# Measurement weight sums made during the first output projection, post bias on VectorE, all last roots ahead of the gelus, last queries evicted in halves, encoder transposes reordered

**Trace summary.** How to read it: one execution, slowest core, us unless ns; L and a number is a source line. 1 busy time by engine, 2 the same in 40 slices (tenths; PEclk the granted TensorE clock), 3 DMA queues, 4 the chain that set the end, 5 groups by cost and what they waited for, 6 DMA issues and landing times.

```text
span 695.3 us, 10503 instructions
## 1 busy us (share of the span) xinstructions
PE 667.4 (96%) x4424; PEld 560.4 (81%) x4424; DVE 441.5 (64%) x614; ACT 264.4 (38%) x369; POOL 137.5 (20%) x94
## 2 busy tenths in 40 slices
PE   7899999999999999999899989999999999999994
PEld 6588887887887878778888878888888888899861
DVE  4963343454113374756680469986999899699876
ACT  3551020211225465554652242534244363323435
POOL 1532031123216858554320000000000000000000
PEclk9999999999999999999999999999999999999998
DMA  7456326572013218692125992096018304880001
GB/s 273 161 221 225 122 121 234 206 267 81 1 63 120 62 67 210 147 218 90 57 76 235 265 377 84 17 342 246 0 54 304 127 1 133 304 335 1 1 1 61
DMA packets 20991, 102.70 MB, mean 148 GB/s; under 512 B 2496, under 2 KB 2752, under 8 KB 14032
## 3 DMA queue, kind: packets, MB, share of 16 engines
q1 hardware_dynamic: 17472, 89.95, 38.3%
q10 hardware_dynamic: 3472, 12.08, 4.4%
HBM read 79.98 MB, written 22.04 MB: 147 GB/s over the span
## 4 chain that ended last, share of the span: by engine, by line
PE 81%; DVE 8%; POOL 4%; ACT 2%; issue 2%; DMA 1%; SPq 0%; ACTq 0%; DVEq 0%
PE bank L634 46%; PE bank L827 24%; PE bank L850 6%; PE bank L765 3%; POOL sq L1541 2%; POOL sq L1538 2%; DVE R L1208 1%; DMA ring<-in_wv 1%; DVE R L1351 1%; DVE R L1170 1%; DVE R_split L1355 1%; PE bank L711 1%; DVE R L1286 0%; PE bank L859 0%; PE bank L867 0%
## 5 line engine op out<-in xcount | busy, mean ns | idle before, releaser
L634 PE MATMUL bank<-R_split 128*128 128x512 f32 x1136 | 273.2, 392 | 1.3 <-DVE R_split L1355 1.0
L634 PEld LDWEIGHTS bank<-R_split 128*128 128x128 f32 x1136 | 213.4, 189 | 48.4 <-issue 2.8
L827 PE MATMUL bank<-R 128*128 128x256 f32 x768 | 168.7, 382 | 2.4 <-issue 2.4
L827 PEld LDWEIGHTS bank<-R 128*128 128x128 f32 x768 | 146.5, 192 | 22.8 <-issue 2.8
L634 PE MATMUL bank<-R_split,ring_split 128*128 128x512 f32 x400 | 103.3, 392 | 0.0
L634 PEld LDWEIGHTS bank<-R_split,ring_split 128*128 128x128 f32 x400 | 74.9, 188 | 15.8 <-issue 0.2
L1518 POOL TENSOR_TENSOR R_split<-ring,R_split 128x1024 fp32r<-128x1024 f32 x17 | 43.5, 2585 | 121.0 <-ACT R_split L897 106.7
L1271 DVE COPY R<-bank 128x512 f32<-128x512 f32 x16 | 11.1, 692 | 62.0 <-PE bank L634 59.7
L850 PE MATMUL bank<-R,ring 128*128 128x128 f32 x384 | 43.4, 275 | 0.8 <-ACT R L1097 0.8
L850 PEld LDWEIGHTS bank<-R,ring 128*128 128x128 f32 x384 | 43.2, 192 | 1.1 <-issue 1.0
L953 ACT ACTIVATE R<-bank 128x512 f32<-128x512 f32 x16 | 9.6, 598 | 79.2 <-PE bank L634 73.1
(11 more groups left out here) (147 smaller groups left out, 751.6 us busy)
## 6 DMA issues: line engine op xcount, KB each, us to landing
R<-weight_sums SPq DMA_DIRECT2D x23, 1024.0 KB, 6.0
R<-in_wint SPq DMA_DIRECT2D x21, 1024.0 KB, 6.0
weight_sums<-R SPq DMA_DIRECT2D x20, 512.0 KB, 3.2
values<-R ACTq DMA_DIRECT2D x16, 512.0 KB, 2.6
R<-values SPq DMA_DIRECT2D x8, 1024.0 KB, 14.7
ring<-in_wv SPq DMA_DIRECT2D x2, 1024.0 KB, 6.6
ring<-in_w2i SPq DMA_DIRECT2D x2, 1024.0 KB, 7.2
ring<-in_wk SPq DMA_DIRECT2D x2, 1024.0 KB, 7.0
```

The costliest lines, as they stand in the source:

```text
L634: mm = pe.matmul(dst, lhs[x], rhs[y], start=start and n == 0, stop=stop and n == 2)
L827: mm = pe.matmul(bank(key)[:, n * EC:(n + 1) * EC], A[:, q, k, at:at + P], wp_[place][:, n, k, :], start=k == 0 and n == 0, stop=k == KD - ...
```

**Starting point.**

- time, median of 3 runs: 697.53 us (696.59 to 697.78)
- the profiled execution: time, span: 697.11 us, 695.3 us
- TensorE (PE) busy: 667.4 us, 96% of the span
- VectorE (DVE), ScalarE (ACT), GpSimd (POOL) busy: 441.5, 264.4, 137.5 us
- mean granted clock of TensorE: 0.99 of full speed
- first output projection (L634), on the chain: 360.2 to 382.2 us
- first two quarter tiles of the interaction (L827): 382.2 to 402.9 us
- last measurement (L850): 657.6 to 668.5 us
- post products with their bias (L867, L871): 668.4 to 685.7 us
- the bias product of one block (L871, two records): 0.86 us (671.81 to 672.67, the next block's start)
- encoder transposes 0 to 2; the fourth; the next product (L634): end 30.0 us; start 32.2; start 32.8
- GpSimd's splits of the weights that `Mv(1, 0)` reads: end 31.4 us
- VectorE, 512 columns from PSUM with a scalar; 256 columns: 0.75 us; 0.42 us
- DMA traffic from 374 to 381 us; from 382 us on: 5 GB/s or less; 205 to 437 GB/s

**Reference program.**

```python
sr, si = enc(er_*), enc(ei_*)                 # gelu(layernorm(x @ W1.T + b1)) @ W2.T + b2, (B, N, D)
q, k, v = complex pairs s @ W.T + b           # real parts from sr, imaginary from si
ar, ai = q . k per head                       # four einsums over the slots
w = softmax(sqrt(ar**2 + ai**2 + 1e-8) * 64**-0.5)
attn_r, attn_i = (w @ v) @ Wo.T + bo
R = attn_r @ int_Wr[n] - attn_i @ int_Wi[n];  I = attn_r @ int_Wi[n] + attn_i @ int_Wr[n]
f = cos(phase between slots i and j) * strength
sup_r, sup_i = sum_ij f * R_j, sum_ij f * I_j
norm = sqrt(sum(sup_r**2 + sup_i**2) + 1e-8);  sup_r, sup_i = sup_r / norm, sup_i / norm
mr = sup_r @ meas_Mr.T - sup_i @ meas_Mi.T;   mi = sup_r @ meas_Mi.T + sup_i @ meas_Mr.T
amp = sqrt(mr**2 + mi**2)
out = gelu(layernorm(amp @ post_W.T + post_b) * post_g + post_be)
```

**Modification.**

1. Units 8 and 9 (sums of the measurement's weights) are loaded right behind the first four interaction weights, into two places of R1 that the values leave free, and are added and stored during the first output projection. Before, unit 8 was loaded once that projection had ended and unit 9 once unit 8 had been added. VectorE's wait for their stores moves to the first `inter` tile.
2. The post bias and the 1/norm factor: one VectorE instruction reads the post bank, multiplies by `rnorm` and adds the bias row into SBUF; the statistics and the normalisation read that. The diagonal matrices (`diag`, ScalarE) and their product in TensorE go; the bank is free once that instruction has run.
3. The order of the last steps: `square(3)` on ScalarE comes before the first post statistics; all four roots of the post statistics come before the first gelu; SyncE issues the output stores in place of ScalarE.
4. The last query tile that VectorE evicts for each head pair is evicted in two halves, and the score begins at the first.
5. `encT(3)` goes behind `Mv(1, 0)`, and VectorE makes the low parts of `Mv(0, 0)` ahead of `hn` of row block 3.

```diff
 def front():
-    steps = [("enc",), ("Mv", 0, 0), ("Mv", 0, 1), ("zv",), ("encT",), ("Mv", 1, 0), ("Mv", 1, 1), ("V", 0)]
+    steps = [("enc",), ("Mv", 0, 0), ("Mv", 0, 1), ("zv",), ("encT", 0, 1, 2), ("Mv", 1, 0), ("encT", 3), ("Mv", 1, 1), ("V", 0)]
     for n in (2, 3):
...
               ("meas", 2), ("evac", 2), ("super", u + 1), ("supT", u + 1), ("form", last, 0), ("form", last, 1), ("square", 0), ("square", 1), ("amp", 0), ("combine", 2),
-              ("amp", 1), ("square", 2), ("meas", last), ("moments", u + 1), ("norm", last), *(("diag", b) for b in range(BT)), ("amp", 2)]
-    steps += [("evac", last), ("post", 0), ("pos", 0), ("square", last), ("post", 1), ("norml", 0), ("amp", last), ("pos", 1), ("out", 0), ("post", 2),
-              ("norml", 1), ("pos", 2), ("norml", 2)]
-    return steps + [("post", last), ("out", 1), ("out", 2), ("pos", last), ("norml", last), ("out", last)]
+              ("amp", 1), ("square", 2), ("meas", last), ("amp", 2)]
+    steps += [("evac", last), ("post", 0), ("moments", u + 1), ("square", last), ("norm", last), ("pos", 0), ("post", 1), ("amp", last), ("norml", 0),
+              ("pos", 1), ("norml", 1), ("post", 2), ("pos", 2)]
+    return steps + [("post", last), ("pos", last), ("norml", 2), ("out", 0), ("out", 1), ("out", 2), ("norml", last), ("out", last)]
 def projections(bt):
...
     if s == "encT":
-        return [(("encT", b), "gelu_ready", 4) for b in range(BT)]
+        return [(("encT", b), "gelu_ready", 4) for b in a]
     if s == "Mv":
...
         c, t, part = a
-        return [(("qk", c, t, n, e), "qk_by_dve" if e else "qk_by_act", 1 if e else 1 + t)
+        return [(("qk", c, t, n, e), "qk_by_dve" if e else "qk_by_act", 1 + ((t, n) == (1, N - 1)) if e else 1 + t)
                 for n in (2 * part, 2 * part + 1) for e in range(2)]
...
     if s == "post":
-        return [(("post", *a), "post_m", 1)]
+        return [(("post", *a), "post_sum", 1)]
     return []
...
     for u, st in enumerate([("M", 0, 0, 1), ("M", 0, 0, 3), ("M", 0, 1, 0), ("M", 0, 1, 2), ("M", 0, 1, 3),
-                            ("qk", 0, 1, 0), ("qk", 1, 1, 0), ("qk", 1, 1, 1), ("attn", 0), ("split", 1, 0)]):
+                            ("qk", 0, 1, 0), ("qk", 1, 1, 0), ("qk", 1, 1, 1)]):
         sums_at[st] = u
...
         dwt = [[later[2][:, 0:1024], later[3][:, 0:1024]], [R3[:, 14336:15360], R3[:, 15360:16384]]]
-        raw.append([R3[:, 2048:4096]] * 2)
-        dwt.append([R3[:, 0:1024], R3[:, 1024:2048]])
+        raw += [[R1[:, 10240:12288]], [None, R1[:, 6144:8192]]]
+        dwt += [[R1[:, 8192:9216], R1[:, 9216:10240]], [R1[:, 10240:11264], R1[:, 11264:12288]]]
         def sums_place(u):
-            return 0 if u < FIRST_SUMS else 1 if u < 8 else 2
+            return 0 if u < FIRST_SUMS else 1 if u < 8 else u - 6
         A = R1[:, 0:6144].rearrange("p (r k q) -> p r k q", r=3, k=KD)
...
                     full(sp, ("M", 1, 1, 3, 1))
-                if u == 8:
-                    full(sp, last_projection(0))
-                if u == 9:
-                    sp.wait_ge(sem("sum_ready"), 18)
                 dst = raw[sums_place(u)][j].rearrange("p (r f) -> p r f", r=2)
...
                     to_add(8)
-                if n == WSLOTS + 2:
+                    to_add(9)
                     added_up(8)
-                    to_add(9)
-                if n == WSLOTS + 5:
                     added_up(9)
...
             sp.dma_start(prow, rows[0:1, 512:2048].rearrange("o (j f) -> o j f", j=3).to_broadcast([P, 3, 512])).then_inc(sem("in_post"), 16)
+            for bt in range(BT):
+                sp.wait_ge(sem("gelu_out"), bt + 1)
+                sp.dma_start(out[bt * P:(bt + 1) * P, :], X[bt][:, 1536:2048]).then_inc(sem("outs"), 16)
+            sp.wait_ge(sem("outs"), 16 * BT)
         @block.tensor
...
                     pe.wait_ge(sem("qk_by_act"), by_act - 1)
-                    read_of(pe, ("qk", c, 1, N - 1, 1))
+                    by_dve = emptied[number[("qk", c, 1, N - 1, 1)]][1]
+                    pe.wait_ge(sem("qk_by_dve"), by_dve - 1)
                     for gq in range(GQ):
+                        if gq == GQ // 2:
+                            pe.wait_ge(sem("qk_by_dve"), by_dve)
                         for x in range(2):
...
                     for k in range(KD):
-                        pe.matmul(bank(key), X[bt][:, 1024 + k * P:1024 + (k + 1) * P], Wp[:, k, :], start=k == 0, stop=False)
-                    pe.wait_ge(sem("in_post"), 16)
-                    pe.wait_ge(sem("diag_norm"), bt + 1)
-                    pe.matmul(bank(key), nd[:, bt], prow[:, 0], start=False, stop=True).then_inc(sem("tile_full"), 1)
+                        mm = pe.matmul(bank(key), X[bt][:, 1024 + k * P:1024 + (k + 1) * P], Wp[:, k, :], start=k == 0, stop=k == KD - 1)
+                    mm.then_inc(sem("tile_full"), 1)
         @block.scalar
...
                     full(act, ("supT", u))
-                    if u == 0:
-                        sums_out(act, 10)
                     act.activation(S(bt)[:, :, 2 * ec:2 * ec + 2, :], bank(("supT", u)).rearrange("p (r j b) -> p r j b", r=2, j=2), ACT.Copy).then_inc(sem("st_ready"), 1)
...
                     act.activation(small[:, 4 + bt:5 + bt], small[:, bt:bt + 1], ACT.Abs_reciprocal_sqrt).then_inc(sem("norm_a"), 1)
-                if s == "diag":
-                    (bt,) = a
-                    if bt == 0:
-                        full(act, ("attn", BT - 1, KD - 1, 1))
-                    act.wait_ge(sem("norm_ready"), bt + 1)
-                    act.activation(nd[:, bt], idn[:], ACT.Copy, scale=small[:, 84 + bt:85 + bt]).then_inc(sem("diag_norm"), 1)
                 if s == "square":
...
                     act.activation(X[bt][:, 1536:2048], X[bt][:, 512:1024], ACT.Gelu).then_inc(sem("gelu_out"), 1)
-                    act.wait_ge(sem("gelu_out"), bt + 1)
-                    act.dma_start(out[bt * P:(bt + 1) * P, :], X[bt][:, 1536:2048]).then_inc(sem("outs"), 16)
-            act.wait_ge(sem("outs"), 16 * BT)
         @block.vector
...
                 for k, op in enumerate((ALU.subtract, ALU.add)):
-                    if u:
+                    if u and u < 9:
                         dve.wait_ge(sem(f"dw_out{k}"), 16 * u)
+                    if u == 9 and k == 0:
+                        dve.wait_ge(sem("sum_ready"), 18)
                     if u >= 8 and k:
...
                 dve.tensor_tensor(lo, bank(key), hi, ALU.subtract).then_inc(sem("mv_lo_ready"), 1)
+            def mv_lo(e, n, hb):
+                key = ("Mv", e, n, hb)
+                k = emptied[number[key]][1]
+                dve.wait_ge(sem("mv_hi_ready"), k if n < 2 else k - KH * len(MV_DVE))
+                dve.tensor_tensor(Mv[n % 2][e][:, hb, 1, :], bank(key), Mv[n % 2][e][:, hb, 0, :], ALU.subtract).then_inc(sem("mv_lo_ready"), 1)
             dve.memset(two[:], FLAG[1]).then_inc(sem("flag_ready"), 1)
...
                         dst = (QQ[:, 1, :] if t else KK[:, 1, :]).rearrange("p (s n b) -> p s n b", n=N, b=TB)[:, :, n, :]
-                        dve.tensor_scalar(dst, bank(key).rearrange("p (s b) -> p s b", b=TB), zc[:, t, 1, c, n:n + 1], None, ALU.add).then_inc(sem("qk_by_dve"), 1)
+                        src = bank(key).rearrange("p (s b) -> p s b", b=TB)
+                        for half in (slice(0, 16), slice(16, 32)) if (t, n) == (1, N - 1) else (slice(0, 32),):
+                            dve.tensor_scalar(dst[:, half], src[:, half], zc[:, t, 1, c, n:n + 1], None, ALU.add).then_inc(sem("qk_by_dve"), 1)
                     if st in sums_at:
...
                     dve.tensor_tensor(MXlo[bt][:, cs], MXf[bt][:, cs], MXhi[:, cs], ALU.subtract).then_inc(sem("mx_lo_ready"), 1)
-                    if st in sums_at:
-                        add_up(sums_at[st])
                 if s == "attn":
                     (bt,) = a
+                    if bt == 0:
+                        add_up(8)
+                        add_up(9)
                     for j in range(2):
...
                         dve.tensor_tensor(A[:, 2, two_, :], A[:, 0, two_, :], A[:, 1, two_, :], ALU.add).then_inc(sem("as_ready"), 1)
-                    if st in sums_at:
-                        add_up(sums_at[st])
                 if s == "combine":
...
                             full(dve, ("supT", u - 2))
+                        elif st == ("inter", 0, *quarter(0)[0]):
+                            sums_out(dve, 10)
                         R, I = (RIs[u % 2][:, r, 2 * np_:2 * np_ + 2, :].rearrange("p n e -> p (n e)") for r in range(2))
...
                     step(refine(rnorm[:, bt:bt + 1], x, y_, "norm_v", t), "norm_v")
-                    dve.tensor_tensor(small[:, 84 + bt:85 + bt], x, rnorm[:, bt:bt + 1], ALU.mult).then_inc(sem("norm_ready"), 1)
                 if s == "square":
...
                     (bt,) = a
+                    pos = X[bt][:, 0:512]
+                    dve.wait_ge(sem("in_post"), 16)
```

(28 more changed lines are left out.)

**Effect.** Run time went down by 1.2%.

The changed kernel takes 688.50 us (median of 4 runs, 687.87 to 690.11) against 697.06 us of the kernel before (4 runs, 694.75 to 697.78): ratio 0.9882, 95% interval 0.9851 to 0.9913. The profiled pair differs by 7.0 us: span 688.3 us against 695.3 us. The profiled run of the changed kernel was the slowest of its four (690.11 us at a mean clock of 0.990; the others 687.87 to 688.55 us at 0.993 and 0.994).

The account below looks back on a forecast made before the run. TensorE, busy 96% of the span, was taken to bound the kernel until the last measurement, then VectorE and ScalarE. Gains of 0.7 + 1.3 + 2.4 + 0.2 = 4.6 us gave 692.9 us, in 8 of 10 cases 691.2 to 695.2.

Parts of the forecast that it names:

- Encoder: Fourth encoder transpose: its 2.2 us wait goes, but GpSimd's splits hold TensorE 1.4 us; about 0.7 us gained.
- Weight sums: Third interaction tile: its 2.4 us wait goes as the sums fit where DMA engines idle, 375 to 382 us.
- Queries in halves: Scores: four waits of 0.9 us at each score's start shrink, a half taking about 0.42 us; 1.3 us gained.
- Tail: After the last measurement: bias products go, square(3) comes sooner, VectorE's single line of work sets the end; 0.2 us gained.
- The way to a slower kernel: First projection: VectorE, waiting for the two loads, releases the third product 6 us late; 701.3 us; chance of slower 0.03.

**Why the prediction was wrong.**

The main cause of the 8.6 us: the change takes away the two long waits of TensorE, and with them the lower clock that usually follows such a wait. In the profiled pair the encoder gave 4.2 us (2.5 of wait and order, 1.7 of clock) and the first interaction tiles 4.2 us (2.4 of wait, 1.6 of clock). The kernel before with these two parts alone took 689.88 us, 7.0 us less than its 696.91 us. With the encoder part alone undone the changed kernel took 691.53 us, with the early weight sums alone undone 693.93 us, against 688.50 us. That the waits are the cause is shown by these times. The clock's share is read from the traces; in the times it is less sure.

The forecast added 0.7 us (encoder), 1.3 (queries in halves), 2.4 (weight sums) and 0.2 (tail) to 4.6 us. Step by step:

- **Encoder, 0.7 us: wrong in two ways.** The forecast said that, with `Mv(1, 0)` (a product of the merged weights) ahead of the fourth transpose, GpSimd's weight splits would hold TensorE a further 1.4 us, until 31.4 us. They don't. 31.4 us is the end of four splits, and the last of those belongs to a later product; `Mv(1, 0)` needs the three before it, which end near 29.3 us. It started at 30.05 us, the moment the third transpose ended, while GpSimd was at its splits until 31.7 us. The whole wait of 2.2 us went. The second error is the clock: behind that wait the kernel before ran at 1.2 GHz until 36.5 us and lost 1.7 us. Together 4.2 us in the profiled pair; undone alone, the part costs 3.0 us in the medians. GpSimd's splits do hold TensorE, but in another way, and inside the 2.2 us: VectorE's eight normalisations take 0.4 us each alone and 2.5 us beside a split, 11.0 us in all, and the step that the transpose waits for stands behind them. In the two profiles with products put ahead of the fourth transpose the splits happened to leave a gap of 0.4 us, the eight took 9.0 us, and there would have been no wait. So this wait need not come in every run, which may be why the medians show less than the profiled pair.
- **Weight sums, 2.4 us: the mechanism was right, the size off.** The wait of 2.4 us went: VectorE now waits for the loads where it is idle, and they have landed by 380 us, using a stretch (376 to 383 us in the kernel before, not 375 to 382) in which the DMA engines moved 8 GB/s or less. The forecast left out the low clock behind the wait, another 1.6 us: 4.2 us in the profiled pair. With this part alone undone the wait came back at 3.4 us, and the kernel took 5.4 us more, though that profile shows no low clock. So the wait isn't a fixed 2.4 us either.
- **Queries in halves, 1.3 us: too much.** Each of the four waits at a score's start fell from 0.9 to 0.6 us, 1.1 us in all. But other waits grew in exchange, most of all that for the softmax in the second pair of heads, from 0.6 to 0.9 us, and only 0.5 us are left by the end of the last score. That term took a shorter wait for time saved, while TensorE waits for VectorE's softmax steps further on. Why those come no sooner, no run here shows.
- **Tail, 0.2 us: the path was right; 0.5 us in the profiled pair, and no run tests it alone.** TensorE's four bias products went and its last product ends at 675.7 us, 12.6 us ahead of the span's end, where nothing waits for it; VectorE's one line of work (667.3 to 685.2 us) took their place, as said. The amplitude of the last block (ScalarE's square) starts 3.6 us sooner, and the four extra VectorE instructions of 0.75 us take 3.0 us of that back.
- **The way to a slower kernel**, VectorE held up by the two loads ahead of the projection's sums, did not come about: those sums were ready at 384.5 us, and the product that needs them starts near 387 us (379.8 plus two products of 3.5 us each), some 2 us later.

What speaks for the waits carrying the clock: in all eight traces of this study every low stretch ahead of the last products starts during or just behind the wait for the transpose, the wait for the third tile or four short waits (0.3 to 1.3 us) ahead of the first projection, never elsewhere. With products whose result nobody uses put into the wait for the third tile, its weights came no sooner and the clock stayed full in the profiled run. In that kernel, which has such products at both long waits, the mean clock was 0.994 to 0.997 in twelve runs, against 0.989 to 0.993 in 23 runs of the kernel before. A wait of 5.0 us put into the changed kernel brought the clock down in the middle of it, and the kernel took 8.2 us more. And the profiled run of the changed kernel, with one low stretch of 1.7 us, took 690.11 us where its three others, at a higher mean clock, took 687.87 to 688.55 us. The Trainium skill states a rule of this kind (TensorE: Matmul & The Clock Gate, "What's actually happening"): the throttled state is the default, and activity releases it. The traces agree as to where the clock falls, to 0.50 while or just after TensorE stood still; they don't show it behind every such stop.

What stays open: the fall isn't certain. A wait of 3.4 us left the clock at 1.00 in the one profile of that kernel, and four short waits, 2.4 us in all, brought it down in two traces and left it in the six others, which have nearly the same waits. Which it is, the profile doesn't tell. Nor is the clock's share in the median settled: with products put into both long waits the median fell by 1.3 us only, with an interval that takes in zero, while its trace was 2.7 us shorter. The 8.6 us therefore hold a part of chance: single runs of the kernel before lie between 694.2 and 699.6 us. Part of that goes with the clock (of the 23 in the last comparison the five fastest have a mean clock of 0.992 or 0.993 and the four slowest 0.989), and part with something else, for which the varying wait at the transpose is a candidate that no run here tests.

**What to carry to other kernels.**

Price a wait of a busy TensorE at its own length plus what the granted clock may lose behind it, here 1.6 to 1.7 us behind four of the five waits of 2.2 to 3.4 us in all traces and nothing behind the fifth: look at the clock in stretches of 1 us behind each wait, as a mean of 0.99 over the span hides it. Before saying that a moved step will wait for another engine, count which of that engine's pieces it truly needs; the engine's busy stretch says nothing on that. Look also at what stands ahead of the awaited step on its own engine: here it was eight instructions, four of them slowed sixfold beside GpSimd's work. And put a load with its arithmetic where both the DMA engines and the waiting engine are idle: a wait of 17.8 us there costs nothing, where 5.5 us amid busy tiles cost 2.4.

**What the runs showed of the hardware.**

- TensorE stopped for 2.2 us and for 2.4 us, and its clock stood at 1.2 GHz from 33.1 to 36.5 us and from 405.1 to 408.6 us, 1.7 and 1.6 us of work lost. Behind a stop of 3.4 us it stayed at full speed in the one profile of that kernel. In a stop of 5.0 us it fell at 401 us, halfway through, and rose at 407.8 us.
- With products whose result nobody uses in the 2.4 us wait for the third tile, the clock stayed at full speed in the one profile, and the mean clock was 0.994 or more in all twelve runs of a kernel with such products at both waits.
- Fp32 products of 32 weight columns and 512 moving took 0.9 us each, as long as those with 128 weight columns (0.86 us); two such groups of 32 columns, in different columns of the array, had run in 0.45 us each in the step before (16 records in 3.63 us).
- VectorE's TENSOR_SCALAR of 128x256 fp32 from SBUF to SBUF took 0.4 us alone and 2.4 to 2.5 us while one of GpSimd's splits (2.4 us each) ran: in the kernel before four of the eight did, and each ended within 0.2 us of a split's end. The Trainium skill says that the two engines share their SBUF interfaces (GPSIMD Engine Reference, "1. Specifications"), with contention for some instructions of VectorE; the trace agrees, 2.5 us against 0.4.
